# The int8 rounding of wq and wp, spread over six tiles each of the expert loop

## The chip, the cores and the metric

One Trainium2 chip, of which the kernel uses one core. The metric is the device time of one launch in microseconds (us). The program runs as one instruction stream per engine: TensorE (PE), VectorE (DVE), ScalarE (ACT), GpSimd (POOL) and SyncE (SP, which only issues DMAs). The streams are written by hand and meet at semaphores, so within an engine the order is the order of the code.

## What is computed

Two gated layers on 4 x 256 tokens of width 256. Cut to what matters here:

```python
x = x + tanh(g_xattn[0]) * fp8_product(layernorm(x), ctx)            # stage 1
x = x + tanh(g_ffn[0])   * moe16_top4(layernorm(x))                  # stage 2: 16 experts, 4 per token
x = x + tanh(g_xattn[1]) * attention(layernorm(x), ctx, wq, wkv, wp) # stage 3
x = x + tanh(g_ffn[1])   * moe8_top1(layernorm(x))                   # stage 4

def _qdq(x):                                                         # int8 rounding, used in stage 3
    s = maximum(max(abs(x), axis=-1, keepdims=True) / 127.0, 1e-08)
    return clip(round(x / s), -127.0, 127.0) * s
q   = _qdq(x) @ _qdq(wq).T + bq
out = _qdq(o) @ _qdq(wp).T + bp
```

`wq` and `wp` are 256 x 256 weights. Their rounding depends on no activation, so it can be done at any time between their load and stage 3.

## The kernel before

Stage 2 sorts the 4096 pairs of token and expert into 47 tiles of 128 rows, each for one expert (TILES0 = 47). The loop over these tiles is a software pipeline that spans all engines:

- POOL gathers the rows of tile i by an indirect DMA into one of six buffers x0 (L638). Gather i waits until PE has turned tile i - 6.
- PE (loop from L1784 on): in iteration i it multiplies tile i by its expert's gate and up weights (L1784), turns the hidden rows of tile i - 1 (a transpose, L1578, which needs DVE's product g of L1307), turns the input of tile i + 2 (L1578 too) and multiplies tile i - 2 by the down weights (L1800).
- ACT applies SiLU to the gate (L827) and copies the result of the down product out (L834); SP stores it (L510).
- DVE, in iteration i: copies the turned hidden rows of tile i - 1 out of PSUM (`tile0_hidden_out`, L1314), copies the turned input of tile i + 2 (`tile0_in`, L1302), multiplies gate and up of tile i (`tile0_hidden`, L1307). Behind that, some iterations have extra work that belongs to later stages: in iterations 8 and 16 `low_weights` (L1294, one subtraction of 128x512), and in iterations 22 and 30 `int8_weights`, the whole rounding of `wq` (22) and of `wp` (30).

`int8_weights(i)` issues nine DVE instructions in a row: the row maxima (L1008), their scale (L1009) and its reciprocal (L1010), the product with the reciprocal plus a rounding constant in two halves (L999), the clip (L1002), the subtraction of the constant (L1004), and two diagonal matrices of the scales (L1065). `step()` puts a semaphore wait behind an instruction, so that the next one sees its result. At the end DVE waits for its own last increment of `s_wquant`.

Behind the loop PE runs the products of the shared expert (`up`, `down_pair`), and turns the rounded wq and wp between them, waiting for `s_wquant` 2 and 4. POOL waits for the stores of all 47 tiles (`s_y0st`), then gathers the 32 x 128 rows of results back (L647); DVE adds them to X (`experts_out`, L1233), and only then come the layer norm and the queries of stage 3. SP waits for the last of these sums (`s_moe`) before it loads the gate and up weights of stage 4.

Scratch: `wtmp` is `qtmp`, free until stage 3; the rounded weights and the diagonals lie in QXT.

Of the kernel before, what the change touches and what calls it, by code (L numbers as in the profile page):

```python
# [11 lines left out]
ALU = mybir.AluOpType  # L12
ACT = mybir.ActivationFunctionType
AX = mybir.AxisListType
# [10 lines left out]
KC = D // P  # L25
# [8 lines left out]
ROUND_INT = 1.5 * 2.0 ** 23  # L34
# [3 lines left out]
def program(nc, x, ctx_2048, g_xattn, g_ffn, w_router0, we1, we3, we2, ws1, ws3, ws2,  # L38
# [4 lines left out]
    CB = S // P  # L43
    HC = C // 2
    E0, _, H0 = we1.shape
    E1, _, F2 = gate_up.shape
    I1 = F2 // 2
    HALF = BANK
# [20 lines left out]
    with ExitStack() as es:  # L69
        def sb(name, shape, dt=F32, stack=es):  # L70
            return stack.enter_context(nc.sbuf_tensor(name, shape, dt))

        def sem(name):
            return es.enter_context(nc.semaphore(name))
# [21 lines left out]
        ident = sb("ident", [P, P])  # L96
# [20 lines left out]
        sw = sb("sw", [P, 2, KC])  # L117
        rw = sb("rw", [P, 2, KC])
# [121 lines left out]
        qw = QXT[:, 0, :].rearrange("p (i c d) -> p i c d", i=2, c=KC)  # L240
        dgw = QXT[:, 1, :].bitcast(F32).rearrange("p (i c n) -> p i c n", i=2, c=KC)
        zero = QXT[:, 0, 0:2 * D].bitcast(F32)
        htT = [QXT[:, i, :].bitcast(F32).rearrange("p (j n) -> p j n", j=JI) for i in range(2)]
        wtmp = qtmp
# [6 lines left out]
        ld = {n: sem("ld_" + n) for n in ("x", "ctx", "gates", "wq", "wp", "wkv", "rt0", "rt1", "bias", "bkv")}  # L251
# [19 lines left out]
        s_wquant = sem("s_wquant")  # L271
# [142 lines left out]
        WEIGHTS_AT = (22, 30)  # L414
# [561 lines left out]
        def _(dve):  # L976
            nsteps = [0]

            def step(ins):

                nsteps[0] += 1
                ins.then_inc(s_step, 1)
                dve.wait_ge(s_step, nsteps[0])
# [12 lines left out]
            def quant_int8(dst, src, scratch, inv):  # L996

                for c in range(src.shape[1]):
                    ins = nc.vector.tensor_scalar(scratch[:, c, :], src[:, c, :], inv[:, c:c + 1], ROUND_INT,  # L999
                                                  ALU.mult, ALU.add)  # L1000
                step(ins)
                step(nc.vector.tensor_scalar(scratch, scratch, ROUND_INT + 127.0, ROUND_INT - 127.0,  # L1002
                                             ALU.min, ALU.max))
                return nc.vector.tensor_scalar(dst, scratch, ROUND_INT, None, ALU.subtract)  # L1004

            def int8_scales(s, inv, src):

                step(nc.vector.tensor_reduce(s, src, AX.X, ALU.max, apply_absolute_value=True))  # L1008
                step(nc.vector.tensor_scalar(s, s, 1.0 / 127.0, 1e-8, ALU.mult, ALU.max))  # L1009
                step(nc.vector.reciprocal(inv, s))  # L1010
# [44 lines left out]
                norm_chunks(0, HC).then_inc(s_xnD, 1)  # L1055
                dve.wait_ge(s_xnD, n)

            def int8_weights(i):

                dve.wait_ge(ld[("wq", "wp")[i]], 16)  # L1060
                w = (wq_sb, wp_sb)[i]
                int8_scales(sw[:, i, :], rw[:, i, :], w)
                quant_int8(qw[:, i], w, wtmp[:], rw[:, i, :]).then_inc(s_wquant, 1)
                for c in range(KC):
                    ins = nc.vector.tensor_scalar(dgw[:, i, c, :], ident[:], sw[:, i, c:c + 1], None, ALU.mult)  # L1065
                ins.then_inc(s_wquant, 1)
                dve.wait_ge(s_wquant, 2 * i + 2)

            dve.wait_ge(s_const, 5)

# [14 lines left out]
            for h in range(2):  # L1085
                dve.wait_ge(s_cv, h + 1)
                c = slice(h * HC, (h + 1) * HC)
# [10 lines left out]
            for h in range(2):  # L1098
                c = slice(h * HC, (h + 1) * HC)
# [7 lines left out]
            for c2 in range(CB):  # L1107
                sxv = sx[:].rearrange("p (b c k) -> p b c k", c=CB, k=KC)[:, :, c2, :]
                ins = nc.vector.tensor_tensor(coef8[:, :, c2], wdeq[:].rearrange("p (b n k) -> p b n k", n=2, k=KC),
                                              sxv.unsqueeze(2).to_broadcast([P, B, 2, KC]), ALU.mult)  # L1110
# [179 lines left out]
            def low_weights(u):  # L1290

                dve.wait_ge(s_whi, u + 1)
                w = u % 4
                nc.vector.tensor_tensor(wlo[w][:], wraw[u % 2][:], whi[w][:].bitcast(F32), ALU.subtract)\  # L1294
                    .then_inc(s_wlo, 1)

            def tile0_in(i):

                dve.wait_ge(s_x0tr, i + 1)
                if i >= 2:  # L1300
                    dve.wait_ge(s_gu0, i - 1)
                nc.vector.tensor_copy(x0T[i % 2][:].rearrange("p k n -> p (k n)"), ps[:, 2 + i % 2, 0:D]).then_inc(s_x0c, 1)  # L1302

            def tile0_hidden(i):

                dve.wait_ge(s_g0, i + 1)
                nc.vector.tensor_tensor(g0[i % 2][:], g0[i % 2][:], ps[:, i % 2, P:2 * P], ALU.mult).then_inc(s_h0, 1)  # L1307

            def tile0_hidden_out(i):

                dve.wait_ge(s_h0tr, i + 1)
                if i >= 2:
                    dve.wait_ge(s_d0, i - 1)
                nc.vector.tensor_copy(h0T[i % 2][:], ps[:, 4 + i % 2, 0:P]).then_inc(s_h0c, 1)  # L1314
# [3 lines left out]
            for i in range(TILES0 + 1):  # L1318
                if i:
                    tile0_hidden_out(i - 1)  # L1320
                if i + 2 < TILES0:
                    tile0_in(i + 2)
                if i < TILES0:
                    tile0_hidden(i)
                if i in WEIGHTS_AT:
                    int8_weights(WEIGHTS_AT.index(i))
                if i in LOW_AT:
                    low_weights(2 + LOW_AT.index(i))

# [794 lines left out]
```

## Time and profile before

| | |
|---|---|
| median of 3 runs | 518.43 us (516.85 to 519.59) |
| profiled execution: device time | 518.28 us |
| its span in the profile | 516.5 us |
| PE busy | 390.5 us, 76% |
| DVE busy | 297.0 us, 57% |
| ACT busy | 187.0 us, 36% |
| POOL busy | 173.2 us, 34% |

The span lies 1.8 us below the device time of the same execution, and this profiled execution lies 0.15 us below the median. Busy shares are means over the whole span; the stages differ much from them, so what a change is worth must be read in its own stretch. The tile loop of stage 2 takes the stretch from about 109 to 193 us.

### The profile page before, as it was taken

What the parts mean: (1) busy time and instruction counts of PE and PEld (TensorE: products, weight loads), DVE (VectorE), ACT (ScalarE), POOL (GpSimd) and SP (SyncE); (2) the same over time, 40 slices, a digit from 0 to 9 for tenths busy, and PEclk for the clock granted to TensorE, in tenths of its full rate; (3) what the DMA queues carried; (4) which work ended last, traced back from release to release, by engine and by line L of the source; (5) the groups of instructions that cost most, each with busy time, mean ns of one, the idle gap of its engine ahead of it and who ended that gap; (6) DMA issues with size and microseconds to landing.
All of it is one profiled execution on the core that took longest, in us unless ns stands there. A gap on an engine that the chain in (4) does not pass through costs nothing.

```text
span 516.5 us, 7305 instructions
## 1 busy us (share of the span) xinstructions
PE 390.5 (76%) x2252; PEld 266.6 (52%) x2252; DVE 297.0 (57%) x810; ACT 187.0 (36%) x376; POOL 173.2 (34%) x249
## 2 busy tenths in 40 slices
PE   2232699669988999822259788888788999999980
PEld 1221457458876888721125444444667555556660
DVE  3999458645566543798774487844876222222243
ACT  1761574614433342110529545556321121112110
POOL 9432453475544505774435202212014000000032
PEclk9955699869999999985557999999889999999995
DMA  7917810045545642332930300112702011111114
GB/s 230 309 54 208 256 56 2 0 103 164 164 129 152 118 122 83 104 102 64 413 123 1 127 38 2 32 32 90 236 11 94 9 48 53 42 42 41 32 54 130
DMA packets 46758, 52.54 MB, mean 102 GB/s; under 512 B 5017, under 2 KB 41633, under 8 KB 46722
## 3 DMA queue, kind: packets, MB, share of 16 engines
q1 hardware_dynamic: 42162, 39.62, 23.7%
q0 software_dynamic: 4560, 12.46, 9.5%
q8 instruction: 20, 0.33, 0.3%
q14 instruction: 16, 0.13, 0.1%
HBM read 38.83 MB, written 13.24 MB: 101 GB/s over the span
## 4 chain that ended last, share of the span: by engine, by line
PE 50%; DVE 27%; issue 7%; POOL 6%; DMA 5%; ACT 4%; POOLq 0%; DVEq 0%
PE ps L2045 10%; PE ps L1578 9%; PE ps L1784 8%; PE ps L2064 5%; DVE mx L1377 4%; PE ps L1800 4%; PE ps L1935 3%; PE ps L1593 2%; POOL y L647 2%; PE ps L1595 2%; PE ps L1594 2%; DVE X L1255 2%; DVE X L1233 1%; PE ps L1709 1%; ACT XN L713 1%
## 5 line engine op out<-in xcount | busy, mean ns | idle before, releaser
L638 POOL DMA_INDIRECT x<-tokens,src_i x47 | 45.2, 962 | 35.0 <-PE ps L1578 29.0
L2045 PE MATMUL ps<-WG,xtT 128*128 x120 | 56.4, 593 | 0.5 <-ACT xtT L955 0.5
L1784 PE MATMUL ps<-W,x0T 128*128 x188 | 50.0, 390 | 1.7 <-issue 1.7
L1377 DVE TENSOR_REDUCE mx<-ps 128x4 f32<-128x1024 f32 x32 | 38.6, 1220 | 19.3 <-PE ps L1892 19.2
L691 POOL DMA_INDIRECT XN<-expert_out,slot_i x8 | 7.9, 988 | 105.6 <-DMA expert_out<-yt 103.5
L1545 DVE TENSOR_TENSOR ht<-QC,ps 128x512 f32<-128x512 f32 x15 | 10.3, 687 | 54.1 <-ACT QC L964 54.1
L919 ACT ACTIVATE PT<-ps 128x1024 f32<-128x1024 f32 x32 | 32.7, 1026 | 22.6 <-PE ps L1914 22.5
L647 POOL DMA_INDIRECT y<-expert_out,slot_i x32 | 31.3, 977 | 27.0 <-DMA expert_out<-y 17.6
L1784 PEld LDWEIGHTS ps<-W,x0T 128*128 128x128 f32 x188 | 36.5, 196 | 7.0 <-issue 2.1
L1935 PE MATMUL ps<-PT,V 128*32 128x256 f32 x256 | 34.3, 387 | 2.4 <-DVE X L1420 1.2
L1314 DVE COPY h0T<-ps 128x128 f32<-128x128 f32 x47 | 13.7, 292 | 33.9 <-PE ps L1578 33.8
L2045 PEld LDWEIGHTS ps<-WG,xtT 128*128 128x128 f32 x120 | 21.6, 190 | 16.3 <-issue 15.5
L1593 PE MATMUL ps<-XH,wlo 128*128 128x512 f32 x64 | 28.9, 451 | 1.4 <-DVE XL L1138 1.4
L1800 PE MATMUL ps<-W,h0T 128*128 x94 | 28.9, 391 | 0.0
L2064 PE MATMUL ps<-WD,QXT 128*128 x120 | 28.4, 379 | 0.0
L807 ACT ACTIVATE hF<-ps 128x512 f32<-128x512 f32 x16 | 9.6, 598 | 49.7 <-PE ps L1595 37.3
L834 ACT COPY y<-ps 128x256 f32<-128x256 f32 x47 | 17.5, 372 | 27.2 <-PE ps L1800 27.2
L1594 PE MATMUL ps<-XL,whi 128*128 128x512 f32 x64 | 26.6, 416 | 0.0
L1595 PE MATMUL ps<-XH,whi 128*128 128x512 f32 x64 | 26.5, 414 | 0.0
L827 ACT ACTIVATE g<-ps 128x128 f32<-128x128 f32 x47 | 13.0, 278 | 31.9 <-PE ps L1784 31.9
L1578 PE MATMUL ps<-ident_b,QC 128*128 128x128 bf16 x64 | 7.3, 277 | 22.3 <-DVE X L1255 10.9
L955 ACT COPY xtT<-ps 128x256 f32<-128x256 f32 x15 | 5.6, 372 | 49.6 <-PE ps L1578 49.6
(312 smaller groups left out, 893.9 us busy)
## 6 DMA issues: line engine op xcount, KB each, us to landing
WG<-in_L_ffn_gate_up_proj SPq DMA_DIRECT2D x8, 1024.0 KB, 8.1
W<-in_L_ffn_we SPq DMA_DIRECT2D x48, 128.0 KB, 2.9
expert_out<-y SPq DMA_DIRECT2D x47, 128.0 KB, 1.9
WD<-in_L_ffn_down_proj SPq DMA_DIRECT2D x8, 512.0 KB, 8.3
dispatched<-QXT SPq DMA_DIRECT2D x1, 1920.0 KB, 8.1
xt<-dispatched SPq DMA_DIRECT2D x15, 128.0 KB, 2.2
expert_out<-yt SPq DMA_DIRECT2D x15, 128.0 KB, 1.7
CX<-in_ctx SPq DMA_DIRECT2D x1, 1024.0 KB, 5.6
```

The lines of the kernel that those rows point to most:

```text
L638: nc.gpsimd.indirect_dma_start(out=x0[i % XBUF][:], out_offset=None, in_=xn_d.ap(), in_offset=bass.IndirectOffsetOnAxis(ap=src0_i[:, i:i + ...
L647: nc.gpsimd.indirect_dma_start(out=y4[:, c, k, :], out_offset=None, in_=yd0.ap(), in_offset=bass.IndirectOffsetOnAxis(ap=slot4_i[:, q:q + ...
L1377: nc.vector.tensor_reduce(mx[:, c2, 4 * q:4 * q + 4].rearrange("p (i two) -> p two i", two=2), ps[:, bank:bank + 2, :].rearrange("p a (i m ...
L1578: ins = nc.tensor.transpose(bank[0:cols, at:at + rows], src, idn[0:rows, 0:rows])
L1593: nc.tensor.matmul(o, lo, rhi, start=first, stop=False)
L1594: nc.tensor.matmul(o, hi, rlo, start=False, stop=False)
L1595: return nc.tensor.matmul(o, hi, rhi, start=False, stop=last)
L1784: ins = nc.tensor.matmul(ps[:, i % 2, 0:2 * P], x0T[i % 2][:, k, :], W0[:, e, k, :], start=(k == 0), stop=(k == KC - 1))
L1800: nc.tensor.matmul(ps[:, 6 + i % 2, 0:D], h0T[i % 2][:], W0[:, e, 2, :], start=True, stop=True)\
L1935: ins = nc.tensor.matmul(o, V[:, b * CB + m, h * (DH + 1):h * (DH + 1) + 32], PT[n % 2][:, h % 2, m, :], start=(m == 0), stop=(m == CB - 1))
L2045: ins = nc.tensor.matmul(ps[:, 2 * (i % 2) + half, :], xtT[i % 2][:, k, :], WG[:, e, k, half * I1:(half + 1) * I1], start=(k == 0), stop=( ...
L2064: ins = nc.tensor.matmul(ps[:, 6, 0:D], htT[i % 2][:, j, :], WD[:, e, j, :], start=(j == 0), stop=(j == JI - 1))
```

## The change

`int8_weights(i)` becomes `int8_weights(i, part)` with six parts. The instructions, their operands and their order are the same; where the nine ran behind iteration 22 (wq) and 30 (wp), one part now runs behind each of the iterations 22 to 27 and 30 to 35.

```diff
+            def int8_weights(i, part):
                 w = (wq_sb, wp_sb)[i]
+                if part == 0:
+                    dve.wait_ge(ld[("wq", "wp")[i]], 16)
+                    step(nc.vector.tensor_reduce(sw[:, i, :], w, AX.X, ALU.max, apply_absolute_value=True))
+                if part == 1:
+                    step(nc.vector.tensor_scalar(sw[:, i, :], sw[:, i, :], 1.0 / 127.0, 1e-8, ALU.mult, ALU.max))
+                    step(nc.vector.reciprocal(rw[:, i, :], sw[:, i, :]))
+                if part == 2:
+                    for c in range(KC):
+                        ins = nc.vector.tensor_scalar(wtmp[:, c, :], w[:, c, :], rw[:, i, c:c + 1], ROUND_INT,
+                                                      ALU.mult, ALU.add)
+                    step(ins)
+                if part == 3:
+                    step(nc.vector.tensor_scalar(wtmp[:], wtmp[:], ROUND_INT + 127.0, ROUND_INT - 127.0,
+                                                 ALU.min, ALU.max))
+                if part == 4:
+                    nc.vector.tensor_scalar(qw[:, i], wtmp[:], ROUND_INT, None, ALU.subtract).then_inc(s_wquant, 1)
+                if part == 5:
+                    for c in range(KC):
+                        ins = nc.vector.tensor_scalar(dgw[:, i, c, :], ident[:], sw[:, i, c:c + 1], None, ALU.mult)
+                    ins.then_inc(s_wquant, 1)
+                    dve.wait_ge(s_wquant, 2 * i + 2)
...
-                if i in WEIGHTS_AT:
-                    int8_weights(WEIGHTS_AT.index(i))
+                for w in range(2):
+                    if 0 <= i - WEIGHTS_AT[w] < 6:
+                        int8_weights(w, i - WEIGHTS_AT[w])
```

## Rows read from the trace of the kernel before

**Rows 1.** Windows: stretches of the tile loop; columns in the first line.

```profile
core 0: us, PE busy (x) PEld busy (x) DVE busy (x) ACT busy (x) POOL busy (x), PEclk, DMA share, GB/s
113.00:123.00 10.00, 10.00 (x58) 8.65 (x57) 5.45 (x20) 4.30 (x13) 6.28 (x7) 1.00 0.51 149
...
147.00:153.00 6.00, 4.55 (x26) 3.54 (x25) 5.18 (x18) 1.60 (x6) 2.15 (x3) 1.00 0.47 131
...
169.00:187.00 18.00, 18.00 (x100) 15.47 (x99) 9.30 (x33) 7.14 (x22) 5.89 (x7) 1.00 0.68 133
```

**Rows 2.** Chain that ended last, round the first rounding and behind the loop.

```profile
146.18 0.86 PE ps L1784 x4
...
152.94 0.86 PE ps L1784 x4
...
193.12 2.86 DMA expert_out<-y
...
196.81 0.94 POOL y L647
```

**Rows 3.** Timeline, DVE: start, length, line; the low_weights tile, two later ones.

```profile
124.95 0.68 DVE L1294 TENSOR_TENSOR wlo<-wraw,whi 128x512 fp32r<-128x512 f32 x1
125.82 0.29 DVE L1314 COPY h0T<-ps 128x128 f32<-128x128 f32 x1 [0.19 <-PE ps L1578]
...
142.07 0.29 DVE L1314 COPY h0T<-ps 128x128 f32<-128x128 f32 x1 [0.79 <-PE ps L1578]
...
189.24 0.29 DVE L1314 COPY h0T<-ps 128x128 f32<-128x128 f32 x1 [0.79 <-PE ps L1578]
```

**Rows 4.** Timeline, DVE, round the rounding of wq.

```profile
147.19 0.29 DVE L1314 COPY h0T<-ps 128x128 f32<-128x128 f32 x1 [0.86 <-PE ps L1578]
...
147.94 0.68 DVE L1008 TENSOR_REDUCE sw<-QC 128x2 f32<-128x512 f32 x1
148.66 0.17 DVE L1009 TENSOR_SCALAR sw<-sw 128x2 f32<-128x2 f32 x1
...
149.06 0.63 DVE L999 TENSOR_SCALAR qtmp<-QC,rw 128x256 f32<-128x256 f32 x2
149.73 0.43 DVE L1002 TENSOR_SCALAR qtmp<-qtmp 128x512 f32<-128x512 f32 x1
150.19 0.43 DVE L1004 TENSOR_SCALAR QXT<-qtmp 128x512 bf16<-128x512 f32 x1
150.53 0.48 DVE L1065 TENSOR_SCALAR QXT<-ident,sw 128x128 f32<-128x128 f32 x2
151.04 0.29 DVE L1314 COPY h0T<-ps 128x128 f32<-128x128 f32 x1
...
153.95 0.29 DVE L1314 COPY h0T<-ps 128x128 f32<-128x128 f32 x1 [0.83 <-PE ps L1578]
```

**Rows 5.** Timeline, DVE, round the rounding of wp.

```profile
162.58 0.29 DVE L1314 COPY h0T<-ps 128x128 f32<-128x128 f32 x1 [0.87 <-PE ps L1578]
...
163.35 0.68 DVE L1008 TENSOR_REDUCE sw<-QC 128x2 f32<-128x512 f32 x1
...
165.58 0.58 DVE L1004 TENSOR_SCALAR QXT<-qtmp 128x512 bf16<-128x512 f32 x1
...
166.58 0.29 DVE L1314 COPY h0T<-ps 128x128 f32<-128x128 f32 x1
...
169.49 0.29 DVE L1314 COPY h0T<-ps 128x128 f32<-128x128 f32 x1 [0.83 <-PE ps L1578]
```

**Rows 6.** Timeline, PE: its waits in the two stalls.

```profile
151.92 0.33 PE L1578 MATMUL ps<-ident,g 128*128 128x128 f32 x1 [1.45 <-DVE g L1307]
...
167.45 0.33 PE L1578 MATMUL ps<-ident,g 128*128 128x128 f32 x1 [1.59 <-DVE g L1307]
```

**Rows 7.** The page's costliest groups: the gathers of the loop.

```profile
L638 POOL DMA_INDIRECT x<-tokens,src_i x47 | 45.2, 962 | 35.0 <-PE ps L1578 29.0
```

**Rows 8.** Windows behind the loop, columns as in Rows 1: clock low, rising, low.

```profile
276.00:277.00 1.00, 1.00 (x10) 0.47 (x8) 0.44 (x1) 1.00 (x2) 1.00 (x3) 0.72 0.00 0
...
366.00:367.00 1.00, 1.00 (x4) 0.76 (x3) 0.93 (x3) 0.00 (x0) 0.00 (x0) 0.50 1.13 355
...
450.00:500.00 50.00, 49.71 (x192) 31.54 (x192) 11.90 (x18) 9.91 (x23) 1.24 (x2) 1.00 0.13 39
```

More of the change, by code:

```diff
@@ L1056, in layernorm @@
                 dve.wait_ge(s_xnD, n)
-            def int8_weights(i):
-                dve.wait_ge(ld[("wq", "wp")[i]], 16)
+            def int8_weights(i, part):
                 w = (wq_sb, wp_sb)[i]
[L1062 to L1067, printed above, removed]
+                if part == 0:
[19 more added lines that the diff above has]
+                    dve.wait_ge(s_wquant, 2 * i + 2)
             dve.wait_ge(s_const, 5)
```

## The prediction, made before the changed kernel was run

> **What bounds the kernel now.** I read the page first for the shape of the span, then the windows of the stretch that the change touches, then the chain of work that ended last, and then the timeline of that stretch instruction by instruction, DVE first.
>
> The windows show a PE-bound loop with two holes. In an undisturbed stretch PE is busy 10.00 of 10.00 us, and later 18.00 of 18.00, while DVE is busy 5.45 of 10; in the six microseconds that hold the rounding of wq PE falls to 4.55 while DVE rises to 5.18 [rows 1]. So DVE, little more than half used in this loop, becomes its bound for a moment. The granted clock is 1.00 in all three stretches (the 2.4 GHz level): the holes do not cost clock in the loop.
>
> The chain says that the loop is on the path that sets the end: its PE pieces are links of it, and behind the loop it goes on through the last store and then POOL's gathers [rows 2]. Between the link at 146.18 and the one at 152.94 lies the first hole: three tiles in 6.76 us. POOL starts its gathers only when all 47 stores have landed, and DVE's sums, the layer norm, the queries and even SP's load of the weights of stage 4 stand behind those gathers. I find nothing in the code behind the loop that is due at a fixed time, so a loop that ends earlier moves all of it.
>
> **The undisturbed tile.** From the copy of the hidden rows (L1314) at 125.82 to the one at 142.07 are ten tiles, 16.25 us, or 1.63 us each [rows 3]. From there to 147.19 are three, 5.12 us, or 1.71 each [rows 3, 4]. From 153.95 to 162.58 are five, 8.63 us, or 1.73 [rows 4, 5]. From 169.49 to 189.24 are twelve, 19.75 us, or 1.65 [rows 3, 5]. Why the middle of the loop is slower by 0.1 us I can't tell from the rows; it begins before the first rounding, so it isn't the rounding's doing.
>
> **What the change removes.** Round the rounding of wq, three tiles take from 147.19 to 153.95, 6.76 us [rows 4]. Round that of wp they take from 162.58 to 169.49, 6.91 us [rows 5]. I take 1.70 us for a tile, between the two neighbouring means and the later 1.65: three are 5.10, so the holes cost 6.76 - 5.10 = 1.66 and 6.91 - 5.10 = 1.81, together 3.47 us. With 1.73 for a tile they cost 1.57 + 1.72 = 3.3, with 1.63 they cost 1.87 + 2.02 = 3.9. PE's own waits for DVE's product g are 1.45 and 1.59 us, together 3.04 [rows 6], which I take as the low end of the gain, since the trace puts these waits down to the held-up DVE without doubt.
>
> **What it adds: twelve steps, each in a tile's gap.** The same instructions stay on DVE, so each part must fit between the product g and the next copy L1314. Start to start, with the wait behind it, the parts of wq take [rows 4]:
>
> - part 0: 148.66 - 147.94 = 0.72 us
> - part 1 (scale and reciprocal): 149.06 - 148.66 = 0.40
> - part 2: 149.73 - 149.06 = 0.67
> - part 3: 150.19 - 149.73 = 0.46
> - part 4: 150.53 - 150.19 = 0.34 to the next start, 0.43 long
> - part 5: 151.04 - 150.53 = 0.51, its wait for s_wquant included
>
> They sum to 3.10 us. For wp the sum is 166.58 - 163.35 = 3.23, as its L1004 took 0.58 in place of 0.43 [rows 4, 5].
>
> The gap is measured by a part-sized instruction that sits in this very place already: low_weights (L1294) starts at 124.95, takes 0.68, and the next L1314 starts at 125.82, after 0.19 us of idle time, waiting for PE as always. So 0.87 us are free, and that tile cost nothing: its L1314 came at PE's pace [rows 3]. The longest part, 0.72, leaves 0.15; part 2, if it were stretched by the 0.15 that L1004 once showed, would take 0.82 and still fit.
>
> Behind the gap lies a second cover. In the hole of wq the copy came at 151.04 where 147.19 + 1.70 = 148.89 was due, 2.15 late, and the loop lost 1.66; in that of wp it came at 166.58 where 164.28 was due, 2.30 late, and the loop lost 1.81 [rows 4, 5]. Both times some 0.49 us were absorbed, since PE doesn't need g the moment that it is there. So a step would have to take about 0.87 + 0.49 = 1.36 us before PE waits. I cost all twelve at nothing. If only this second cover were gone, still nothing; if both were, the cost would be the whole of the parts, 3.10 + 3.23 = 6.3 us, as the upper end of an unknown. A gain below nothing has a reason against it: no instruction goes away. I take 0, since the row of L1294 is the nearest one in kind, length and place.
>
> **What stands behind the waiting DVE.** Each part's semaphore waits are now followed by L1314 of the next tile instead of by the next part. The waits take some 0.04 us each and lie in the sums above. The load of wq and wp, for which part 0 waits, was no wait before and is asked for at the same tile. No DMA is moved on any queue. POOL's gathers run beside the parts; they take 0.96 us each and their waiting is for PE (29.0 of 35.0 us) [rows 7], and six buffers lie between a gather and its use, so a gather that is delayed by a part does not reach PE. PE needs the rounded weights only behind the loop, and the last part now runs behind iteration 35 of 47, eleven tiles ahead.
>
> **What is late next.** With the holes gone, the loop runs at PE's pace from end to end, at 1.63 to 1.73 us a tile. The sum, against the profiled execution's own time: 518.28 - 3.47 = 514.8 us. That execution lies 0.15 us under the median of 518.43, so no correction is worth making.
>
> **Where the clock can alter this.** Behind the loop the granted clock is half in places. It is 0.50 up to about 276 us and 0.72 in the microsecond from 276, the one in which it rises; PE is busy the whole of that microsecond [rows 8], so what PE does there is on the path. At 366 us it is 0.50 once more with PE fully busy, while in the long last stretch it is 1.00 [rows 8].
>
> The rule of the Trainium skill that speaks against the plain sum is in TensorE: Matmul & The Clock Gate, section What's actually happening: the activity window is free-running and isn't started by the kernel, so the moment at which the clock changes varies. By the rule a change of the clock need not move with the work; by the plain sum it does. The rows of one execution can't show which, and the spread of the three runs, 2.7 us, leaves room for the rule.
>
> **The rivals.**
>
> - *The clock's rise stays where it is.* If the rise near 276.4 us does not move while the work comes 3.5 us earlier, the 3.5 us ahead of it run at half the clock where they ran at full: 1.75 us of work are lost, and the time is 514.8 + 1.75 = 516.5 us. For it: PE is busy there without a gap. Against it: PE's activity, which made the clock rise, moves along. The short low stretch at 366 us can go or double in the same way, and each such stretch of some 3 us is worth 1.5 us either way; if it goes, 513.3 us. [...]
> - *The gap is smaller than the steps need.* If each step between two tiles cost 0.29 us, twelve of them would cost 3.5 and the time would be unchanged at 518.3. Against it stand L1294 and the absorbed 0.49 us. For it: part 0 has only 0.15 us of idle time left, and twelve steps in two runs of six neighbours were never seen, only single ones.
> - *The end of the loop isn't what the rest waits for,* so the change does not do what the chain says: then also about 518.3. Against it: the store and POOL's gathers follow each other on the chain.
> - *Slower: the clock falls in a stretch where PE is the bound.* In 450 to 500 us PE is busy 49.71 of 50 at clock 1.00 [rows 8]. To come out over 0.5% slower (above 520.9), the 3.5 gained and 2.6 more must be lost, 6.1 us of work, or 12 us more at half the clock in such stretches. At 15 us more, for instance, the time is 514.8 + 7.5 = 522.3. For it: such low stretches exist at all. Against it: none is in the long stretch, and the change makes PE busier, not idler.
>
> **How the numbers follow.** The forecast has 0.63, with a range of its own of 513.6 to 515.9. The rise that stays has 0.16 (516.5), a low stretch that goes 0.06 (513.3), gaps too small 0.05 and the loop off the path 0.05 (518.3 both), slower 0.05 (522.3). The range runs from 512.8 (the larger gain of 3.9 and a low stretch less, cut a little) to 517.0, past the clock's rival; the 0.15 or so left out are those of 518.3 and slower, and what is beyond the lower end. What a measurement of this kernel can tell from no change is about 0.5%, 2.6 us: faster means below 515.8. The forecast lies 1.0 us below that, close enough that a run's usual scatter takes a few hundredths of it. So faster 0.66, within 0.5% 0.29, slower 0.05.
>
> **What would show it right or wrong.** In the profile after: L1314 starts 1.6 to 1.75 us apart all through, no PE wait for DVE's g beyond 0.5 us between 113 and 190, PE fully busy in the windows that had 4.55 of 6; each part directly behind an L1307, with 0.1 to 0.5 us of idle time before the next L1314; the first POOL gather L647 at about 193.3 in place of 196.81; from there to the end the same distances, but for where the clock changes. It would be wrong if L1314 behind the parts came late by over 0.5 us, if L647 started early and the end did not, or if tiles with a part took longer than tiles without.

## The result and the profile after

The changed kernel takes 515.56 us in the median of 22 runs (512.62 to 519.37), the kernel before 518.72 in 22 runs beside them (516.07 to 524.94). The ratio is 0.9945 with a 95% interval of 0.9925 to 0.9965, so 2.85 us less (1.8 to 3.9). The profiled execution has a span of 512.7 us in place of 516.5; the engines' busy times are the same within 1 us, as only places were changed.

The window of the changed kernel over the middle stretch of [rows 1] (columns as there):

```profile
147.00:153.00 6.00, 6.00 (x34) 4.83 (x33) 4.34 (x16) 2.23 (x8) 3.46 (x4) 1.00 0.54 159
```

PE was busy 4.55 of 6.00 us there and is now busy for all of it.

The timeline of VectorE in the changed kernel, the parts of wq (its L1328 is the copy that was L1314, L1321 the product that was L1307; compare [rows 4]):

```profile
146.23 0.29 DVE L1328 COPY h0T<-ps 128x128 f32<-128x128 f32 x1 [0.87 <-PE ps L1593]
...
146.99 0.68 DVE L1063 TENSOR_REDUCE sw<-QC 128x2 f32<-128x512 f32 x1
147.99 0.29 DVE L1328 COPY h0T<-ps 128x128 f32<-128x128 f32 x1 [0.33 <-DVE sw L1063]
...
150.44 0.73 DVE L1069 TENSOR_SCALAR qtmp<-QC,rw 128x256 f32<-128x256 f32 x2
151.43 0.29 DVE L1328 COPY h0T<-ps 128x128 f32<-128x128 f32 x1 [0.25 <-DVE qtmp L1069]
...
155.59 0.70 DVE L1079 TENSOR_SCALAR QXT<-ident,sw 128x128 f32<-128x128 f32 x2
156.60 0.29 DVE L1328 COPY h0T<-ps 128x128 f32<-128x128 f32 x1 [0.30 <-DVE QXT L1079]
```

Each part lies between a product and the next copy, and 0.25 to 0.33 us of idle time are left behind the longest (for wp as little as 0.16, behind L1069). The trace puts that idle time down to the part's own semaphore, but the copies keep PE's pace: from 146.23 to 156.60 are six tiles, 1.73 us each, and the three tiles ahead of them took 1.71. The parts of two instructions run longer than in the block (L1069 0.73 against 0.63, L1079 0.70 against 0.48), and it doesn't matter.

PE's waits for the product, in the list of waits of the changed kernel from 112 to 190 us, are down to

```profile
PEld ps L1593 <- DVE g L1321: 0.8, 2, 0.5
```

which is 0.8 us of weight loading in two places, at 113.10 and 186.54 us, the two ends of the loop, and none at a part; none of the matmuls waits for the product any more (they waited 3.04 us in [rows 6]). The chain shows what comes of it behind the loop (it was 196.81 in [rows 2]):

```profile
188.47 3.01 DMA expert_out<-y
...
192.30 0.95 POOL y L647
```

The length of the loop serves as a measure below, as it doesn't hang on what the clock does elsewhere: from the ninth copy of the hidden rows to the last. It was 191.56 - 125.82 = 65.74 us and is 186.91 - 124.86 = 62.05, so 3.69 less. The span is 3.8 less. Of this, 0.96 were there before the ninth copy, where both programs are the same, and some 0.9 were lost again behind the loop.

The 0.96 us are mostly the clock's. From 30 to 60 us PE does the same work in both profiles (busy for 12.45 and 12.44 us), but the granted clock is 0.50 in the kernel before and 1.00 in the changed one; where PE's work becomes dense at the end of this stretch, the kernel before falls 0.36 us behind (61.87 against 61.51 for the same instruction). At 99 us the clock falls in the kernel before while PE still works (32 small matmuls take 1.49 us in place of 0.97). The change has no part in this, as both programs are the same up to there: eight of the fourteen profiles of this study have the low stretch from about 27 to 61 us and six have not. Those with it have a mean granted clock of 0.88 to 0.89, the others 0.92 to 0.93; of the changed kernel's 22 executions eight are of the first kind (median 516.3 us) and fourteen of the second (514.5).

### The profile page after: what moved, and what is told of

It reads as the page before. It is cut to its first block, busy times and chain, and to the rows that moved or that the text cites. A ratio compares the mean times of both kernels' runs of the same rounds, so it can differ in the third digit from the quotient of the medians.

```text
span 512.7 us, 7305 instructions
## 1 busy us (share of the span) xinstructions
PE 389.6 (76%) x2252; PEld 266.1 (52%) x2252; DVE 296.4 (58%) x810; ACT 187.2 (37%) x376; POOL 172.7 (34%) x249
## 4 chain that ended last, share of the span: by engine, by line
PE 51%; DVE 26%; issue 6%; POOL 6%; DMA 5%; ACT 4%; POOLq 0%; DVEq 0%
PE ps L2060 10%; PE ps L1593 9%; PE ps L1799 8%; PE ps L2079 5%; DVE mx L1392 4%; PE ps L1815 4%; PE ps L1950 3%; PE ps L1608 2%; POOL y L647 2%; PE ps L1610 2%; PE ps L1609 2%; DVE X L1269 2%; DVE X L1247 1%; PE ps L1724 1%; ACT XN L713 1%
## 5 line engine op out<-in xcount | busy, mean ns | idle before, releaser
L647 POOL DMA_INDIRECT y<-expert_out,slot_i x32 | 31.0, 968 | 27.2 <-DMA expert_out<-y 17.8
L1328 DVE COPY h0T<-ps 128x128 f32<-128x128 f32 x47 | 13.7, 292 | 31.2 <-PE ps L1593 28.7
```

The lines of the kernel that those rows point to most:

```text
L647: nc.gpsimd.indirect_dma_start(out=y4[:, c, k, :], out_offset=None, in_=yd0.ap(), in_offset=bass.IndirectOffsetOnAxis(ap=slot4_i[:, q:q + ...
```

## The experiments

Those of one profile are told by the loop's length; the code that they change is that of the tile loop of VectorE, where not said otherwise.

**No step in the loop.** Both roundings whole, ahead of it:

```diff
+            int8_weights(0)      # behind the step of cs0, with a scratch of its own
             hidden(0)
...
             tile0_in(1)
+            int8_weights(1)
             for i in range(TILES0 + 1):
...
-                if i in WEIGHTS_AT:
-                    int8_weights(WEIGHTS_AT.index(i))
```

> Whole rounding of both weights ahead of the tile loop, in waiting times of VectorE, with a scratch of its own; no rounding step is left in the loop. The loop's length is read from the ninth copy of the hidden rows to the last: 65.74 us in the kernel before, 62.05 in the changed one. My theory (the twelve steps are free in their gaps): 62.0 within 0.15, and the time of the changed kernel, about 515.5 us, ratio to the kernel before 0.9945. Rival (each step costs something on its own): the loop is shorter than 62.05, by 0.5 us or more, and the time goes below 515. Rival (the loop is off the path): the loop is shorter and the time stays at that of the kernel before.

Measured: 517.55 us against 519.29 of the kernel before, ratio 0.9974 (0.9946 to 1.0001); loop 62.99 us. Neither number is what my theory gave. The loop is longer than that of the changed kernel though it has less to do, so this run can't tell what the steps cost; something larger moved: PE's own pace went to 1.72 us a tile from 128.5 us on, where the changed kernel ran at 1.63 until 141.1 (the runs on PE's sequencer below). A further 1.0 us came in ahead of the loop, whose first gather is at 102.99 in place of 101.97. The place in the loop's gaps is the better one.

**Two and three parts per tile.**

```diff
                 for w in range(2):
-                    if 0 <= i - WEIGHTS_AT[w] < 6:
-                        int8_weights(w, i - WEIGHTS_AT[w])
+                    for part_of in range(6):
+                        if i == WEIGHTS_AT[w] + part_of // 2:    # // 3 for three parts
+                            int8_weights(w, part_of)
```

> Two parts behind each of three tiles for each weight: 1.12, 1.13 and 0.85 us against a gap of 0.87 us. If beyond the gap some 0.49 us are absorbed once in a run of neighbouring tiles: the loop (62.05 in the changed kernel) grows by 0 to 0.2 us. If nothing beyond the gap is absorbed: by 1.0 us. If 0.49 us are absorbed anew in each tile: by 0.

> Three parts behind each of two tiles for each weight: 1.79 and 1.31 us against a gap of 0.87 us. The 0.49 us absorbed once in a run: the loop grows by (0.92 + 0.44 - 0.49) x 2 = 1.7 us over 62.05. Absorbed anew in each tile: by 0.43 x 2 = 0.9. Nothing absorbed: by 2.7.

Measured: 514.65 and 515.55 us, one run each. With two parts the copies stand 1.88, 1.89, 1.74 and 1.26 us apart (147.82 to 154.59): four tiles in 6.77 us, where 1.72 each gives 6.88 and 1.63 gives 6.5; behind tile 30 they take 6.67. So at most 0.27 and 0.15 us were lost, though 1.12 us don't fit into the gap; "nothing beyond the gap" (1.0 for both) is out. The loop is 62.92 us long, as PE's slower pace began early here too. With three parts:

```profile
147.42 0.29 DVE L1328 COPY h0T<-ps 128x128 f32<-128x128 f32 x1 [0.87 <-PE ps L1594]
...
149.96 0.29 DVE L1328 COPY h0T<-ps 128x128 f32<-128x128 f32 x1
...
152.00 0.29 DVE L1328 COPY h0T<-ps 128x128 f32<-128x128 f32 x1
...
153.24 0.29 DVE L1328 COPY h0T<-ps 128x128 f32<-128x128 f32 x1 [0.42 <-PE ps L1594]
```

This is the timeline of VectorE in the kernel with three parts per tile. Three tiles take 5.82 us, 0.8 over three of 1.68, and the same behind tile 30. The sum of 1.6 (1.4 with 1.71 for a tile, 1.9 with 1.63) fits the cover that is used once in a run of neighbours (1.7), not the one renewed in each tile (0.9).

**Doses in runs of six tiles.**

```diff
+                for first, size in ((2, 768), (9, 1024), (37, 512)):
+                    if first <= i < first + 6:
+                        dve.wait_ge(ld["wq"], 16)
+                        dve.wait_ge(ld["wp"], 16)
+                        step(nc.vector.tensor_reduce(mx[:, 0, 0:1], part(QC[:], F32)[:, 0:size], AX.X, ALU.max,
+                                                     apply_absolute_value=True))
```

> The changed kernel with a useless reduction on VectorE added in three runs of six tiles: of 768 columns (about 1.0 us) in tiles 2 to 7, of 1024 (about 1.26 us) in tiles 9 to 14, of 512 (0.72 us, the size of the longest part) in tiles 37 to 42. Gap of 0.87 us renewed in each tile, 0.49 more only once in a run: the three runs grow by 0.3, 1.85 and 0 us. The 0.49 us renewed in each tile as well: by 0, 0 and 0. A gap for single steps only, which neighbours use up (the rival of small gaps): the third run grows too, by 0.5 us or more.

Measured: 516.37 us, loop 64.05. The run of 1024 columns, in the timeline of VectorE of this kernel:

```profile
124.47 0.28 DVE L1328 COPY h0T<-ps 128x128 f32<-128x128 f32 x1
...
125.20 1.22 DVE L1346 TENSOR_REDUCE mx<-QC 128x1 f32<-128x1024 f32 x1
126.45 0.29 DVE L1328 COPY h0T<-ps 128x128 f32<-128x128 f32 x1
...
137.58 0.29 DVE L1328 COPY h0T<-ps 128x128 f32<-128x128 f32 x1 [0.42 <-PE ps L1599]
```

In the run there is no idle time ahead of the copies, and each tile takes 1.98 us: VectorE has become the bound. Seven tiles take 13.11 us, 1.7 over seven of 1.63, where 1.85 was expected of the gap renewed and the rest used once. The run of 768 columns cost 0.2 (0.3 expected). That of 512 columns, the size of the longest part, ran at 1.62 to 1.69 us a tile, so the gap of 0.87 us is there again in each tile, and the rival of small gaps has fallen.

**The rounding twice,** in the kernel before: behind each `int8_weights` the same nine instructions once more, with scales of their own.

> The kernel before with each of the two roundings done twice in its place, so that each hole is 3.1 to 3.2 us longer on VectorE. If the cover of gap and absorbed time is used up once per hole and the end hangs on the loop: the loop from the ninth copy to the last grows from 65.74 by 6.3 to 72.0 us, and the time of the kernel before by 6.3 us, 1.2% (ratio 1.012). If the rest of the kernel doesn't wait for the loop's end, or takes part of it up: the loop grows and the time by less than 3 us.

Measured: 529.98 us against 518.63, ratio 1.0226 (1.0176 to 1.0276), 11.7 us more; loop 202.64 - 125.98 = 76.66 us, 10.9 more. The end follows the loop nearly one to one, as the theory has it, but both grew by far more than 6.3. The windows of this kernel tell why (columns as in [rows 1]):

```profile
150.00:155.00 5.00, 1.64 (x9) 1.09 (x7) 4.62 (x16) 0.90 (x3) 0.95 (x1) 0.90 0.38 105
155.00:157.00 2.00, 0.69 (x3) 0.70 (x4) 1.40 (x6) 0.00 (x0) 0.00 (x0) 0.50 0.00 0
157.00:160.00 3.00, 3.00 (x10) 2.35 (x10) 0.73 (x3) 0.57 (x2) 0.95 (x1) 0.50 0.19 49
```

PE waits 4.66 us for the product here, the granted clock falls to 0.50 (1.2 GHz) and stays there for some microseconds of full work; two of the next tiles take 3.20 and 2.08 us in place of 1.63. Over the four tiles from the late copy on that is about 2.2 us more per hole (8.29 and 8.43 us, where 1.24 and three of 1.63 would be 6.13). The two together, 4.5 us, and the 6.3 that were expected make up the 10.9. The holes of the kernel before, with PE waits of 1.45 and 1.59 us, left the clock at 1.00.

**Only wq in steps;** wp whole behind tile 30.

> The changed kernel with the rounding of wp whole again behind tile 30, that of wq in its six steps. The holes are independent of each other: the loop, but for the changes of PE's own pace, is 62.05 + 1.8 = 63.9 us, with no PE wait for VectorE's product round wq and one of 1.6 round wp. If the gain came from something else than the holes, it isn't halved.

Measured: 517.58 us, loop 64.77. Round wp three tiles take 6.87 us, 1.8 over three of 1.70, with a PE wait for the product of 1.5; round wq there is none. The rest of the 64.77 is PE's pace, slower from 127 us on.

**Parts ahead of the product.**

```diff
-                if i < TILES0:
-                    tile0_hidden(i)
                 for w in range(2):
                     if 0 <= i - WEIGHTS_AT[w] < 6:
                         int8_weights(w, i - WEIGHTS_AT[w])
+                if i < TILES0:
+                    tile0_hidden(i)
```

> The changed kernel with each part ahead of the product g of its tile (between the copies and the product) in place of behind it. VectorE's work per tile is the same and fits into PE's pace, but g comes later by the part. If some 0.49 us lie between g and PE's need for it: PE waits 0.23 us for the 0.72 us part and 0.18 for the 0.67 us part, near 0 for the others, and the loop grows by 0.8 us for both weights. If only the sum of VectorE's work per tile counts: by 0. If g is needed at once: by the whole of the parts, up to 6.3 us.

Measured: 518.92 us, loop 64.38. The tiles with the two longest parts take 1.99 and 1.91 us (wp: 2.00 and 1.91), those with the last part, of 0.51 us, 1.88 and 1.78, the others 1.66 to 1.72. The six from 148.34 take 10.85 us, 0.5 over six of 1.72; those from 162.70 take 10.74, 0.4 to 0.8 over. So about 1 us for both weights, 0.8 expected (the uneven pace leaves room for 0.9 to 1.3): the same work in the same tiles costs something as soon as it delays what PE waits for.

**PE's sequencer.** The slower pace in the middle of the loop was left open by the prediction, and it blurs the loop's length in the runs above. One kernel fixes each tile's expert in the program, so that stage 2 is computed with other experts than the router's:

```diff
...                  # the first three the same way
-                    expert0[i + 3] = pe.value_load(texp0_i[0:1, i + 3:i + 4], min_val=0, max_val=E0 - 1)
+                    expert0[i + 3] = (i + 3) * E0 // TILES0
```

> The changed kernel with each tile's expert fixed in the program in place of loaded into a register of PE's sequencer from the table; the results of that stage are then those of other experts. It tells where the slower pace of 1.72 us a tile from about the nineteenth tile to the thirty-second comes from, with its idle time of 0.25 us in every second tile that no engine ends. If it is PE's sequencer with its register loads: every tile takes 1.63 us or less and the loop from the ninth copy is 60.9 us or less (38 tiles, the last two at 1.41 and 0.91). If it is VectorE's parts or the transfers: the slower tiles stay, and the loop is about 62 us.

Measured: 511.41 us, loop 60.86: 1.63 us a tile throughout, as expected of the sequencer. The changed kernel itself had six places such as this one, in every second tile from 144 to 161 us (PE's weight loads, changed kernel):

```profile
144.15 0.14 PEld L1593 LDWEIGHTS ps<-ident,g 128*128 128x128 f32 x1 [0.23 <-issue]
```

The weight load is late there by 0.2 to 0.3 us with no engine that it waits for, while the matmuls show no idle time of their own (6.00 of 6.00 us busy in the window above). A second way to unload the sequencer keeps the expert's lookup and drops waits that an earlier wait of the same stream has met already:

```diff
             def tile0_up(i, e):
                 pe.wait_ge(s_x0c, i + 1)
-                if i >= 2:
-                    pe.wait_ge(s_h0, i - 1)
...
             def tile0_turn(i):
-                if i >= 2:
-                    pe.wait_ge(s_x0c, i - 1)
...
             def tile0_hidden_turn(i):
                 pe.wait_ge(s_h0, i + 1)
-                if i >= 2:
-                    pe.wait_ge(s_h0c, i - 1)
```

> The changed kernel without three of the eight semaphore waits that PE's sequencer takes per tile, all three already met by an earlier wait of the same engine (for g of the tile before last ahead of the gate and up products, for the input copy ahead of the next turn, for the hidden copy ahead of the hidden turn). If PE's own sequencer sets the slower pace of 1.72 us a tile: the slower stretch goes or shrinks, the loop from the ninth copy to the last is 60.9 to 61.3 us in place of 62.05 or 62.9, and the time 1 to 2 us under that of the changed kernel run beside it. If only the register load counts, or the pace comes from elsewhere: nothing changes, 62 to 63 us.

> The changed kernel once more, on the same chip as the run before it. The start of the slower pace differed between kernels that are the same up to there (tile 19 in the changed kernel, tile 12 in that with two parts per tile). If it differs from execution to execution, this one's loop can be 62.05 or up to 62.9 us; if it hangs on the program, 62.05 again. Time about 515.5 us, ratio to the kernel before 0.9945 within 0.003.

Measured side by side: without the waits 514.4 us, ratio to the kernel before 0.9925 (0.9898 to 0.9951), loop 60.81 with 1.63 us a tile in the mean of every stretch (single tiles 1.57 to 1.68). The changed kernel once more: 514.6 us, ratio 0.9918 (0.9888 to 0.9949), loop 61.26, in which the slower pace shows in a few tiles only. So the slower pace hangs on what PE's stream holds besides its matmuls, and how much of it an execution has differs between executions of the same program (62.05 and 61.26). All ten profiles with eight waits and the register load have tiles of more than 1.7 us outside the holes, none of the four with less has. Whether PE's sequencer is late in carrying these instructions out or in fetching them isn't shown. The time of the leaner kernel is not lower than that of the changed one beside it.

**The holes by themselves.** The same three waits taken out of the kernel before, and the leaner changed kernel a second time:

> The kernel before, with the whole roundings in their place, without the same three redundant waits of PE. With PE's own pace even at 1.63 us a tile, the two holes are measured by themselves: the loop from the ninth copy to the last is 60.8 us, that of the changed kernel without the waits, plus 1.75 and 1.9, together 64.4 us. If the change's gain was in part one of pace (the holes made PE's pace worse, or the steps better), the difference to 60.8 is another than 3.5 us. Time: 3 to 4 us over that of the next run.

> The changed kernel without the three waits, once more, beside the run before it. Loop 60.8 us as in its first run if the even pace is the program's and not chance; time about 514.5 us, ratio to the kernel before 0.992.

Measured: 517.5 us, ratio 0.9984 (0.9965 to 1.0003), and 515.08 us, ratio 0.9934 (0.9915 to 0.9953). The loops are 190.11 - 125.64 = 64.47 and once more 60.81 us. The holes are now plain: 3.66 us, where 3.47 was predicted. Three tiles round wq take 6.70 us, 1.82 over three of 1.625, and round wp 6.69. The timeline of VectorE in the kernel before without the waits, at wq:

```profile
146.77 0.29 DVE L1314 COPY h0T<-ps 128x128 f32<-128x128 f32 x1 [0.79 <-PE ps L1578]
...
153.47 0.29 DVE L1314 COPY h0T<-ps 128x128 f32<-128x128 f32 x1 [0.79 <-PE ps L1578]
```

With the steps, the six tiles with parts take 9.81 us twice, 0.06 over six of 1.625 (9.75), and the tile behind them takes 1.57, so that seven take 11.38 us, which is seven of 1.625: the last of the copies comes 0.06 us late, and nothing of that is left one tile on. The twelve steps cost nothing.

**Outside the loop.** The same pair differs by 2.4 us in the medians, not by 3.66 (3 to 4 were expected). In its two profiles the spans differ by 2.0: 0.4 went ahead of the loop and 1.25 behind it. What went ahead is in part the low stretch from 27 to 61 us: all twelve runs of the kernel before without the waits have a mean clock of 0.92 or more, of the leaner changed kernel only five of twelve, and the median of these five is 514.3 us, 3.2 less than 517.5. From the last copy of the loop to the end of the span the profiles of this study show 324.4 to 327.0 us (before 324.9, changed 325.8 and 325.6, leaner 326.9 and 327.0, the kernel before without the waits 325.8). The largest single piece is this: from the first matmul of stage 4's tiles to the end it is either 116.0 to 116.2 us (before, changed) or 117.8 (changed once more, leaner both times). The windows with the first matmuls of these tiles, of the changed kernel's second profile (they start at 394.64) and then of the kernel before (400.47):

```profile
396.00:400.00 4.00, 4.00 (x7) 1.57 (x6) 0.00 (x0) 0.00 (x0) 0.00 (x0) 0.62 0.00 0
```

```profile
400.00:404.00 4.00, 3.53 (x8) 1.63 (x9) 0.00 (x0) 0.37 (x1) 0.00 (x0) 1.00 0.16 37
```

Stage 4's tiles begin after PE has waited for their input (from 392 to 396 us it is busy for 2.44 of 4 in the first of the two). In some executions the clock falls there and the first matmuls run at 1.2 GHz, in others it stays at 1.00; it is worth 1.7 us. Whether a loop that ends earlier makes it more likely stays open: it fell in five of fourteen profiles, in none of the three with both roundings whole in the loop, but also not in that with fixed experts, whose loop ends earliest of all, nor in that with three parts per tile.

There are other such places. In seven of the fourteen profiles (the second of the changed kernel, both leaner ones, the kernel before without the waits, the doses, the parts ahead of the product and the fixed experts) the clock is at 0.50 for 3 to 4 us more between 280 and 290 us, under full work of PE. From the first products with the values to stage 4's tiles these take 124.6 to 126.3 us, the other seven 124.3 to 124.5. None of this explains the 0.9 us that the first pair lost behind the loop: there 0.6 of them had gone by the first products with the values (84.51 us behind the last copy in the kernel before, 85.08 in the changed one), with the clock at 0.50 up to there in both from about 37 us behind that copy on. Where these 0.6 went stays open.

## Why the prediction was right, point by point

- **The bound.** Right: the holes are gone, PE is fully busy in their place, and the doubled rounding shows that the end follows the loop (10.9 us in the loop, 11.7 in the time).
- **What the change removes.** 3.47 us were summed, from 1.66 and 1.81. The loop lost 3.69 in the first pair of profiles and 3.66 with PE's pace even (1.82 and 1.82). The term was sound and 0.2 small, within the 3.3 to 3.9 that the prediction gave for other lengths of the undisturbed tile.
- **What it adds.** Nothing was forecast for the twelve steps, and with an even pace nothing is left of them a tile behind the last. The gap of 0.87 us, read off one instruction of the same size, held in runs of neighbours.
- **The second cover.** The 0.49 us beyond the gap exist, but only once in a run of neighbouring tiles, since VectorE catches up only with what the gaps leave. The prediction's "1.36 us before PE waits" can hold for a single step at most, and no run has one of that size; in a run of tiles, 1.25 us from the dose's start to the next copy made VectorE the bound. With an even pace it is 0.38 us (the copy came 2.20 us late at wq, and 1.82 were lost).
- **What is late next.** "PE's pace from end to end, at 1.63 to 1.73 us a tile" was right in its numbers. That the upper one comes from PE's stream of instructions and not from its array, the prediction could not tell.
- **The signs.** The copies stand 1.57 to 1.78 us apart in the tiles from the ninth on, but for the last two (1.6 to 1.75 said), the tiles with parts take 1.73 like those ahead of them (1.71), and the first gather L647 came at 192.30 us (193.3 said), earlier by the 0.96 us that were there before the ninth copy.
- **The rivals.** The clock's rise did not stay where it was. In the windows of single microseconds the kernel before shows the rise by 0.72 in the one from 276 [rows 8]; the changed kernel has

```profile
272.00:273.00 1.00, 1.00 (x9) 0.43 (x8) 0.36 (x1) 1.00 (x2) 1.00 (x3) 0.82 0.00 0
```

  with 0.50 up to 272, so it rose 4.2 us earlier, and the first products with the values (L1935) came 276.07 - 271.99 = 4.1 us earlier. Over all fourteen profiles, in which these products begin between 267.8 and 286.9 us, the rise next to them lies between 1.1 us ahead and 1.1 behind (six of them had a short rise about ten microseconds before that went away again). It follows the work, loosely. The Trainium skill (TensorE: Matmul & The Clock Gate, What's actually happening) says that the window over which the clock gate watches PE is free-running. That would fit the looseness, but not a rise that stays. The other half of this rival, a short stretch at half the clock that comes or goes and is worth some 1.5 us, was right in kind and size (1.7) and wrong in place: I looked at 366 us, and it is at 396. Low stretches of some 7 us in all lie between 358 and 380 us in every profile (up to 390 in the doubled rounding, whose work is 11 us later); they moved with the work and neither went nor doubled. The small gaps and the loop off the path are refuted. The slower case did not come about, but its mechanism did in the doubled rounding: a PE wait of 4.66 us took the clock down where PE is the bound.
- **The size.** 514.8 us were forecast and 515.56 measured; the ratio gives 2.85 us where 3.47 were summed, and its interval (1.8 to 3.9) holds both. The second comparison, 0.9918, gives 4.3 (2.6 to 5.8). The loop gives more than was forecast, and what the end doesn't get of it lies outside the loop: where the clock is low differs between executions, and in the first pair 0.6 us behind the loop stay open. That the time came so near to the sum is in part luck, as the scatter of single executions (512.6 to 519.4) is larger than the whole gain. "Faster by over 0.5%" was right by 0.05%, with an interval that begins at 0.35%.

## What to carry to other kernels

Long off-path work that must be queued on an engine that feeds a pipeline belongs cut up behind the piece that the bound engine waits for, in parts shorter than the idle time that recurs there; the same parts one place earlier cost about 1 us here. Measure that gap from an instruction of the same size in the same place, and count it per tile, not any slack beyond it, which is there once. And judge such a change first by the length of the stretch that it touches: 3.7 us showed there at once, while 22 runs of the whole kernel left it between 1.8 and 3.9.

## What the runs showed of the hardware

- What PE's stream holds besides matmuls can set the pace while its array looks fully busy: with eight waits and one register load per tile the pace went to 1.72 us for up to twenty-one tiles, with weight loads late by some 0.25 us and no engine that they wait for; without the register load, or with three waits fewer, it was 1.63 throughout (loops of 60.86 and 60.81 us against 61.26 to 62.99).
- An idle PE wait of 1.5 us did not touch the clock at 1.00; one of 4.66 us brought it to 0.50, and the loss behind it was about 2.2 us, beside the wait itself.
- Executions of one program differ in where the clock is low. A stretch of 34 us at 0.50 from 27 us on, with PE busy for 12.45 of 30 us in it, cost 0.36 us; one of 3 to 4 us at the start of stage 4's tiles, with PE fully busy, came with 1.7 us more to the end.
